# A graph-attention kernel on eight cores: first lists by pairs of groups, a rebuilt end, and one-hots of list places on 16-bit operands

**Profiler page.** The page is one execution under the profiler, slowest core; times in us unless marked ns, Lnnn a source line. Parts: engine busy times, 40 slices in busy tenths (PEclk is TensorE's granted clock), DMA queues, the critical chain, the costliest instruction groups (busy, mean ns, idle before and its releaser), DMA issues.

```text
span 266.0 us, 1612 instructions; the slowest of 8 cores (251.1 to 266.0 us)
## 1 busy us (share of the span) xinstructions
PE 43.2 (16%) x229; PEld 24.3 (9%) x229; DVE 200.6 (75%) x625; ACT 156.7 (59%) x158; POOL 113.7 (43%) x191
## 2 busy tenths in 40 slices
PE   0500010010100100000000100011800700047870
PEld 0100000000000100000000000010200600034330
DVE  0455999999999888626998899943599858968393
ACT  4699400263569999979961637699802870045550
POOL 8500018537057057751706168777105710340171
PEclk9999999999999999999999999999955685558997
DMA  6999999999999979998824665778301830040002
GB/s 148 305 257 258 294 319 322 344 326 330 312 317 327 317 275 252 314 314 299 246 104 131 221 200 178 236 225 301 108 0 15 301 127 1 0 130 0 2 26 65
DMA packets 16166, 54.88 MB, mean 206 GB/s; under 512 B 3408, under 2 KB 5986, under 8 KB 14048
## 3 DMA queue, kind: packets, MB, share of 16 engines
q0 software_dynamic: 11040, 36.57, 43.4%
q1 hardware_dynamic: 3392, 17.30, 20.6%
q10 hardware_dynamic: 1716, 0.82, 1.4%
HBM read 63.93 MB, written 0.52 MB: 242 GB/s over the span
## 4 chain that ended last, share of the span: by engine, by line
DVE 70%; DMA 10%; issue 9%; POOL 4%; PE 3%; another core or an unknown queue 1%; ACT 0%; SPq 0%; DVEq 0%; POOLq 0%
DMA arena<-own_upper 8%; DVE arena L866 6%; DVE arena L737 6%; DVE arena L925 5%; DVE arena L921 4%; DVE arena L739 3%; DVE arena L923 3%; POOL arena L479 3%; DVE arena L741 2%; DVE arena L869 2%; DVE arena L946 2%; DVE arena L789 2%; DVE arena L927 2%; DVE arena L1074 2%; DVE arena L1194 2%
## 5 line engine op out<-in xcount | busy, mean ns | idle before, releaser
L661 ACT ACTIVATE arena<-arena 128x2048 bf16<-128x2048 bf16 x36 | 75.0, 2085 | 25.1 <-DMA arena<-first_upper,arena 13.7
L479 POOL DMA_INDIRECT arena<-first_upper,arena x32 | 34.7, 1083 | 48.6 <-DVE arena L896 40.8
L669 ACT ACTIVATE arena<-arena 128x3072 bf16<-128x3072 bf16 x12 | 35.2, 2937 | 6.7 <-DMA arena<-third_upper,arena 6.7
L479 POOL DMA_INDIRECT arena<-second_upper,arena x20 | 20.7, 1037 | 30.9 <-DVE arena L896 16.5
L737 DVE TENSOR_TENSOR arena<-arena 128x2048 bf16<-128x2048 bf16 x16 | 19.7, 1230 | 15.3 <-DMA arena<-own_upper 15.2
L675 ACT ACTIVATE arena<-arena 128x128 f32<-128x128 f32 x25 | 10.0, 480 | 30.4 <-DVE arena L962 30.4
L517 POOL TENSOR_TENSOR arena<-arena 128x8 f32<-128x8 f32 (+1 forms) x4 | 5.7, 1434 | 35.7 <-DVE arena L958 35.7
L479 POOL DMA_INDIRECT arena<-third_upper,arena x16 | 16.5, 1034 | 9.8 <-DVE arena L894 5.9
L479 POOL DMA_INDIRECT arena<-blocks_x,arena x17 | 17.5, 1029 | 7.0 <-issue 7.0
L866 DVE TENSOR_TENSOR arena<-arena 128x2048 bf16<-128x2048 uint32 (+2 forms) x11 | 19.3, 1753 | 0.0
L688 ACT ACTIVATE arena<-arena 128x1024 f32<-128x1024 f32 x19 | 18.2, 1044 | 0.0
(11 more groups left out here) (204 smaller groups left out, 223.8 us busy)
## 6 DMA issues: line engine op xcount, KB each, us to landing
arena<-own_upper SPq DMA_DIRECT2D x16, 1024.0 KB, 21.5
arena<-x ACTq DMA_DIRECT2D x1, 512.0 KB
arena<-first_upper,arena POOLq DMA_INDIRECT x32, 16.8
out<-arena SPq DMA_DIRECT2D x4, 128.0 KB, 2.4
arena<-second_upper,arena POOLq DMA_INDIRECT x20, 8.5
arena<-blocks_x,arena POOLq DMA_INDIRECT x17, 4.2
arena<-W ACTq DMA_DIRECT2D x1, 256.0 KB, 24.5
arena<-third_upper,arena POOLq DMA_INDIRECT x16, 4.9
```

The lines of the kernel that those rows point to most:

```text
L479: pool.indirect_dma_start(to, None, rows, bass.IndirectOffsetOnAxis(index, 0), bounds_check=last, oob_is_err=False).then_inc(landed, 16)
L661: act.activation(ring_n[k % RN], ring_n[k % RN], ACT.Sigmoid, bias=start[:, n:n + 1], scale=scale[:, n:n + 1].bitcast(F32), accum_out=reac ...
L669: act.activation(third[n], third[n], ACT.Sigmoid, bias=from_d[:, n:n + 1], scale=scale_d[:, n:n + 1].bitcast(F32), accum_out=reach_d[:, n: ...
```

**Starting point.**

| | us |
|---|---|
| three runs | 270.97, 266.6, 271.29; median 270.97 |
| profiled execution, its own time | 267.77 |
| its span, core 1 (the slowest) | 266.0 |
| spans of the other cores | 251.1 to 263.2 |
| VectorE (DVE) busy on core 1 | 200.6 |
| ScalarE (ACT) busy | 156.7 |
| POOL busy | 113.7 |
| PE busy | 43.2 |
| data moved by DMA | 54.88 MB |

**Task.**

```python
h = relu(layernorm(x))                                  # 8192 x 128
proj = einsum('nf,hfo->hno', h, W)                      # 4 heads
scores = leaky_relu(s_src[:, :, None] + s_tgt[:, None, :], 0.2)
attn = softmax(adj[None] + scores, axis=1)              # over axis 1: down each column
vals = elu(einsum('hij,hjo->hio', attn, proj) + h[None])
out = x + vals.mean(axis=0)
```

**Patch.** It has these parts. The 32 first tiles are judged in two lists, one for each pair of groups (16 tiles in, 10 tiles out), in place of four (8 in, 5 out). The narrow order becomes first 0 to 3, second 0, second 1 (ten tiles each), and VectorE folds 18 of the 52, ScalarE 34. In `place` the low part is computed as a bf16 number, compared with a bf16 table `iota_slots` that POOL fills once, and the one-hot is stored with the list's tiles innermost (`at_lo[:, :, t]` are PE's weights). Deep batches are (0, 8), (8, 14), (14, 16), each with its own statistics; VectorE folds three deep tiles instead of four; `scales` of set 1 is a Newton root on VectorE, the other sets' are on POOL. POOL issues all gathers of the third tiles with only `scales(0)` between the two lists, and no wait for summed tiles ahead of the tied row's gathers. For the tied row, PE turns its h and projects it with W ahead of the verdict; the own columns are projected before it is known, and the tied part is added by one matmul a tile. ScalarE loads the table of the exponential ahead. VectorE instructions that another one follows without a wait no longer raise the step semaphore.

```diff
-    BATCHES = [(0, 4), (4, 8), (8, 16)]
+    BATCHES = [(0, 8), (8, 14), (14, 16)]
...
-    VECTOR_OF = {("first", 0): (), ("first", 1): (4, 7), ("first", 2): (1, 4, 6), ("first", 3): (1, 4, 6),
-                 ("second", 0): (1, 3), ("second", 1): (1, 3), ("second", 2): (1, 3), ("second", 3): (1, 3)}
+    VECTOR_OF = {("first", 0): (), ("first", 1): (1, 3, 5, 7), ("first", 2): (2, 5, 7), ("first", 3): (2, 4, 7),
+                 ("second", 0): (2, 4, 7, 9), ("second", 1): (2, 5, 7, 9)}
...
-    DEEP_BY_VECTOR = {3, 7, 11, 14}
+    DEEP_BY_VECTOR = {3, 7, 10}
...
-        at_lo = A.take([GT, P], BF16)
+        at_lo = A.take([P, GT], BF16)
...
+                pool.tensor_copy(iota_slots, iota_lo.unsqueeze(2).to_broadcast([P, P, GT]))
...
-                        if n == ROOTS_AHEAD_OF:
-                            roots(1)
                         if n == IN_OWN_RING:
                             free_deep()
...
+                def scales(s):
+                    pool.wait_ge(n_var, s + 1)
+                    pool.tensor_tensor(rstd[s], var[s], power[s], ALU.pow).then_inc(n_std, 1)
+                    pool.wait_ge(n_std, POWERED.index(s) + 1)
+                    pool.tensor_tensor(nmr[s], mean[s], rstd[s], ALU.mult).then_inc(n_scale[s], 1)
...
+                for g in range(NG):
+                    gather_first(g)
+                for l in range(NP):
+                    gather_second(l)
+                gather_deep(range(0, TT))
+                scales(0)
                 gather_deep(range(TT, ND))
-                roots(2)
+                pool.memset(own_r[:, OWN:OWN + F], 0.0).then_inc(c_x, 1)
+                scales(2)
+                scales(3)
+                pool.wait_ge(c_x, 1)
                 pool.wait_ge(idx_rs, 1)
-                pool.wait_ge(q_used, IN_OWN_RING)
                 gather(own_r, own_x, idx_r, r_in[0])
                 gather(rest_r[0], rest0, idx_r, r_in[1])
                 gather(rest_r[1], rest1, idx_r, r_in[2])
-                roots(3)
+                scales(4)
+                pool.wait_ge(c_code, 1)
+                pool.tensor_scalar(hot_tied, iota_own, code_r, None, ALU.is_equal).then_inc(c_hot, 1)
...
-                        mm = pe.matmul(slots_ps[:, 0:slots * c], at_lo[:, t, :],
+                        mm = pe.matmul(slots_ps[:, 0:slots * c], at_lo[:, :, t],
...
+                def add_tied(t):
+
+                    pe.matmul(v_ps[t][:, :], hot_tied[:, t * P:(t + 1) * P], v_won,
+                              start=False, stop=True, skip_group_check=True).then_inc(e_v, 1)
...
-                    step(dve.tensor_scalar(lo_i[:, 0:tiles], rank_i[:, 0:tiles], P - 1, None, ALU.bitwise_and))
                     step(dve.tensor_scalar(hi_i[:, 0:tiles], rank_i[:, 0:tiles], 7, None, ALU.logical_shift_right))
                     after_steps()
-                    step(dve.tensor_tensor(at_lo[:, 0:tiles, :], lo_i[:, 0:tiles].unsqueeze(2).to_broadcast([P, tiles, P]),
-                                           iota_lo.unsqueeze(1).to_broadcast([P, tiles, P]), ALU.is_equal))
+                    step(dve.scalar_tensor_tensor(lo_b[:, 0:tiles], hi_i[:, 0:tiles], -float(P), rank_i[:, 0:tiles], ALU.mult, ALU.add))
...
+                    step(dve.tensor_tensor(at_lo[:, :, 0:tiles], lo_b[:, 0:tiles].unsqueeze(1).to_broadcast([P, P, tiles]),
+                                           iota_slots[:, :, 0:tiles], ALU.is_equal))
...
+                    for _ in range(3):
+                        after_steps()
+                        step(dve.tensor_tensor(t, y, y, ALU.mult))
+                        after_steps()
+                        step(dve.scalar_tensor_tensor(t, t, -0.5, var[s], ALU.mult, ALU.mult))
+                        after_steps()
+                        step(dve.scalar_tensor_tensor(y, t, 1.5, y, ALU.add, ALU.mult))
...
-                    dve.tensor_scalar(hot[ND], iota_own, code_r, win_r, ALU.is_equal, ALU.mult).then_inc(q_hot, 1)
+                    dve.wait_ge(c_tied_v, 1)
+                    dve.tensor_scalar(v_won, v_tied, win_r, None, ALU.mult).then_inc(q_hot, 1)
...
+                fold(("first", 1))
                 next_list(0)
-                fold(("first", 1))
+                fold(("first", 2), ("first", 3))
                 next_list(1)
-                fold(("first", 2))
-                next_list(2)
-                fold(("second", 0), ("first", 3))
-                next_list(3)
                 keys_of(0)
+                fold(("second", 0))
                 judge_second(0)
```

389 lines of the change are left out of this document (200 added, 189 removed).

**Effect.** The changed kernel takes **247.4 us** (median of 4 runs, 247.0 to 249.7) against 269.1 us for the kernel before (4 runs, 266.6 to 271.3): a ratio of 0.927, 95% interval 0.918 to 0.935. The ratio compares fast executions alone, since a program on eight cores also has a slower state, and so it is not the quotient of the two medians (0.919). On record stood 252 us, range 240 to 269, faster by over 2% at 0.79. The profiled execution took 247.04 us for a span of 245.3, 20.7 us less than that of before.

What follows compares the result with a forecast made beforehand. The prediction took VectorE to bound the kernel, near full along with transfers up to about 115 us, then pacing everything. Its terms summed to -16.3 us, from 267.8 to 251.5 us; it predicted 252 us, range 240 to 269.

Steps and rivals of the forecast that it cites:

- The sum for a core without pauses: All terms of the change added up, VectorE's saved work and waits against added work: -16.3 us.
- laid-out order: VectorE's schedule on an undisturbed core: own lists done at 86.8 us, through pair and second lists, own variances to 158.
- Strided weights: PE's one-hot weights 32 bytes apart: taken at 0 to 1 us; by the cacheline rule 13.7 us more.
- one-hots: 16-bit list one-hots on VectorE at 1.23 us, not 2286 ns: own stage -4.0, second lists -1.3, tied row -1.1 us.
- Pair lists: First lists on VectorE: two of 6.3 us in place of four totalling 20.0 us, -7.4 us.
- two folds more: VectorE folds ten narrow tiles ahead of the lists instead of eight, each 2.10 us: +4.2 us.
- The end: Tied row: all but one matmul and one exp moves ahead of the mark, first elu 2 us behind it: -3.4 us.
- POOL's wait and the Newton root: POOL's wait for variances ahead of the last gathers goes, -3.9 us; a Newton root on VectorE costs +2.2 us.
- The base: Starting time of the sum: the profiled execution, 267.8 us, with core 1's span of 266.0 us, pauses included.
- pauses much as they are: Main forecast: VectorE's idle stretches on the slowest core stay about as before; chance 0.50.
- without a limit: Gathers without a limit on how many are outstanding: little in the diff answers to it, costed at nothing.
- The first rival: VectorE's pauses vanish or fall under waits, giving core 5's path, 239 us; chance 0.15.

Runs made afterwards that it cites:

- experiment 1: The changed kernel with one-hots of places made as before (uint32 operands, tiles outermost, PE's weights contiguous): 248.6 us.
- experiment 10: The kernel before with only the 16-bit one-hots and their strided read-back added: 265.2 us, ratio 0.999.
- experiment 4: The changed kernel with first lists made by group again, four of 8 tiles into 5, second gathers still by pairs: 253.0 us.
- experiment 6: The changed kernel with VectorE folding two, not four, narrow tiles of the second pair's second half, the others going to ScalarE: 244.0 us.
- experiment 8: The changed kernel with all eight projections of the own columns behind the verdict, each just ahead of its tied add: 249.0 us.
- experiment 3: The changed kernel with the second listed set's Newton root moved from VectorE back to POOL, ahead of deep tile 10: 245.7 us.
- experiment 5: The changed kernel with 64 one-element stores put on VectorE ahead of its first own chunk: 245.4 us.
- experiment 9: The changed kernel with 24 extra 2 KB transfers issued by SyncE into an unread tile, run on another chip: 246.9 us.
- experiments 5 to 8: experiment 5, experiment 6, experiment 8, and the changed kernel with the product's last two tiles opened and projected just ahead of their tied adds: 246.7 us.
- experiment 12: The changed kernel with two fewer VectorE folds, the second set's root on POOL, and a POOL stop ahead of the fifth deep tile: 242.5 us, ratio 0.902.

**Why the prediction came out as it did.**

**The sum for a core without pauses held as a total.** -16.3 us on record, -17.1 by the quiet cores (-14.7 on core 0, -17.3 on core 5). The laid-out order was met, each list 2 to 3 us later than on record: first pair's done at 103.8 us on core 5 (101.5 on record), second pair's at 123.4 (120.3), second lists at 139.2 and 158.0 (136 and 155.2). The last own list was done at 88.5 (87). The last deep gather was issued at 182.9 (185), POOL's wait for variances between the gathers was 1.39 us on core 5 (no more than 3; but 3.94 and 5.80 on cores 1 and 3), VectorE busy 189.3 us (187). That the total came out so near is in part luck, as the terms show.

**Several terms inside it did not.**
- Strided weights, taken at 0 to 1 us: 2.3 us (experiment 1), 2.2 us (experiment 10). Sixteen small matmuls "still in 0.7 to 0.8 us" was wrong: the wait for their product is 1.29 us and the load 166 ns. The low bound was the nearer, but not the value. The Trainium skill's rule on cachelines (page "SBUF — State Buffer") has the sign right; the 13.7 us that I hung on it were six times too many. With the one-hots it goes the other way from the rest: 8.5 us in the sum, 5.1 by experiment 1, and 6.3 of an expected 8 by experiment 10.
- Pair lists, -7.4 us: -6.2 us (experiment 4). The two folds more, +4.2 us: taking two folds away, in the second stage, gives 0.9 us by the rest (experiment 6), as POOL's gathers are waited for then. The net was better than the -3.2 of the sum.
- The end, -3.4 us: undoing the projections alone costs 5.3 us (experiment 8). I priced one tile's head start; what counted was the step of the train, 1.18 us on average against 1.79. The mark-to-elu figure was missed all the same: 2.85 us on core 3 and not 2, TensorE being still at its last projections:

```profile
226.59 0.49 DVE L1129 TENSOR_SCALAR arena<-arena 128x512 f32<-128x512 f32 x1
...
227.29 1.02 PE L614 MATMUL bank<-arena 128*128 128x512 f32 x2
...
229.93 0.69 DVE L1228 SCALAR_TENSOR_TENSOR arena<-arena,bank 128x512 f32<-128x512 f32 x1 [2.77 <-ACT arena L739]
```

- POOL's wait and the Newton root (-3.9, +2.2): putting the root back on POOL costs 2.2 us (experiment 3), against the 1.7 net. But the -3.9 were read on core 1, and most of POOL's 14.99 us there were VectorE's pauses passed on: on cores 4 to 6 of before that wait was 3.82 us. VectorE's own waits for gathered blocks were 3.9 us on core 1 and 6.9 to 7.8 on the quiet cores, and in the changed kernel there are none on those. Core 5 of before (us in total, times, longest):

```profile
DVE arena L1005 <- DMA arena<-blocks_x,arena: 7.5, 5, 4.0
```

  On the base that the sum fitted, this term was by these waits (an estimate: 7.5 less 3.9) some 3 to 4 us too small; no run prices that difference by itself.

These misses have both signs and in part cancel. The undoings above are not independent, and their sum must not be read as the gain.

**The base is where most of the 4 us between the sum's 251.5 and 247.4 lie.** The quiet cores gave 0.8 us more than the sum, the slowest core's distance from them shrank by 3.6. I kept "pauses much as they are", because they were "tied to a place in VectorE's instruction stream and to a moment with many gathers under way". The first half of that step failed, and the second was not used: experiment 5 moves the stream by 64 and the pauses stay, experiment 9 moves them to another die. What they follow, as far as these runs tell, is a long run of POOL's gathers. With second gathers issued by pairs the run of 18 around 107 to 122 us became 8 and 10 and that pause went (in experiment 4, which keeps this order with four lists, it is gone too; in experiment 10, which does not, it stands). The prediction found little behind the words "without a limit" and put them at nothing; no limit was lifted, but the order of the gathers changed, and with it the 9 us of pauses of core 1's first stretch went; in all, pauses shrank by 14.8 us on core 1 and 7.5 on core 3. The spans got less than that (core 1's distance from the quiet cores fell by 6.2 us, core 3's by 0.8), as a core that paused seems to wait less for transfers afterwards (3.9 us for blocks on core 1 of before, 7.5 on core 5), and on core 3 the pauses now delay its last gathers. The first rival (pauses fall, 239 us) was a part of what happened, at a third of its size. Of POOL's 5.80 us wait on core 3, 1.39 are there on core 5 too; the rest is near the 3.6 us of pauses just ahead of it and the 1.1 us longer wait for the second list's read.

**What stays open.** Why VectorE stops behind a long run of gathers, and why mostly on two cores of one die, which die depending on the chip. Cores 4 to 7 had runs of up to 23 without a pause, and so had core 0; in experiments 5 to 8 cores 0 and 2 paused too, for 0.9 to 2.5 us. So a long run is needed as far as seen, but not enough, and whether its length counts or the number of gathers under way was not separated. The pause near 190 us stands at a step that waits for a gathered block whose landing has no record; that it is a late landing is not excluded (the block was issued over 20 us earlier), while the ones near 160 us stand at steps that wait for VectorE alone. The trace of the pausing die also lacks records of landings (1184 of some 1780 on core 3 before), but still did in experiment 12 (1435 and 1444 on cores 1 and 3), so missing records do not by themselves make pauses. The Trainium skill's page "NOTIFIC — Programmer's Manual", section "When the ring fills", says that a record queue in its default mode loses the record that doesn't fit; no run here shows in which mode these queues are. Whether the recording itself stops VectorE on those cores could not be tried, since every execution here is recorded. Between 12 and 16 gathers I have no point.

**What to carry to other kernels.**

Read all cores before the slowest: here the sum belonged to the quiet ones, and the slowest core's extra was a second effect with another cause. When an engine idles with nothing outstanding, lay its pauses beside every other engine's timeline over several kernels before naming a cause; two cheap runs (shift the stream, another chip) removed three plausible ones. Don't take a wait for the base of a sum from the slowest core without looking at the same wait on the others. And price a moved operation by the step of the train that it is in, not only by its own length.

**What the runs showed of the hardware.**

- VectorE pauses of up to 4.9 us each (core 3, experiment 6) in the second half of 16 or more gathers that POOL issues without a break, or just behind them, most on cores 1 and 3 of two chips and 5 and 7 of another, and not on every core with such a run. In experiment 12 breaks of 2 to 2.8 us after 8 or 4 gathers left none; the cause is not known.
- A comparison with one repeated bf16 operand: 1220 ns for 128x2048 with the repetition in an outer dimension, 2285 ns with it innermost.
- 128x128 bf16 weights with elements 32 bytes apart load in 166 ns against 110 to 112 contiguous, and the matmuls behind them take 231 against 203 ns.
